# Squares added in three slots of their own, the y1 buffer cleared three slots on, mixing from a tile's second slot

## What was changed

The three additions of a norm's squares are put into slots counted back from the norm's own: in part A the first comes three slots before it, the second one slot before, and the last two (`acc`, `zqs`, now `add_third`) in the slot of the norm; all stand at the start of their slot, ahead of the product and the scan. The squares of the upper half go with them. In part B the additions keep their slots and order, but for the norm of its last tile but one, which comes one slot sooner. The y1 buffer is cleared in slot 45 and not in 42, and the first `y1` loads are issued in slot 46 and not in 43. The mixing for the next tile begins in the second slot of a tile and not in the first.

```diff
-STAT_AT.update({T + t: NU + 8 * t + 11 for t in range(T - 1)})
+STAT_AT.update({T + t: NU + 8 * t + (11 if t < T - 2 else 10) for t in range(T - 1)})
...
-        SQ_AT.setdefault(max(free + k // 2, UIDX[(t, 2 * k + 1)] + 2), []).append((t, k))
+        SQ_AT.setdefault(max(free, UIDX[(t, 2 * k + 1)] + 2) if k < 2 else STAT_AT[t] - 5 + k, []).append((t, k))
...
-    ADD1_AT[max(free, UIDX[(t, 3)] + 2)] = t
-    ADD2_AT[max(free + 2, UIDX[(t, 7)] + 2)] = t
+    ADD1_AT[STAT_AT[t] - 3] = t
+    ADD2_AT[STAT_AT[t] - 1] = t
+    ADD3_AT[STAT_AT[t]] = t
     if t < LAST:
         ADD1_AT[NU + 8 * t + 8] = T + t
-        ADD2_AT[NU + 8 * t + 10] = T + t
+        ADD2_AT[STAT_AT[T + t] - 1] = T + t
+        ADD3_AT[STAT_AT[T + t] - 1] = T + t
...
-        at = (2, 2, 3, 3, 4, 4, 5, 5) if t == 1 else (0, 1, 1, 2, 3, 3, 4, 5)
+        at = (2, 2, 3, 3, 4, 4, 5, 5) if t == 1 else (1, 2, 2, 3, 3, 4, 5, 5)
...
-                if s == 43:
+                if s == 46:
                     for k in range(NB):
                         load_y1(0, k)
...
-                if s == 42:
+                if s == 45:
                     g.wait_ge(s_st[3][0], 16)
                     g.wait_ge(s_st[3][1], 16)
                     g.memset(bass.AP(y1a, 0, [[NB * (N + 1), 128], [N + 1, NB]]), 0.0).then_inc(s_zero, 1)
...
                 v.tensor_tensor(out=zq[:, 0:2 * N], in0=zq[:, 0:2 * N], in1=zq[:, 2 * N:4 * N],
                                 op=ALU.add).then_inc(s_add2, 1)
+
+            def add_third(q):
                 v.wait_ge(s_add2, q + 1)
                 v.tensor_tensor(out=acc[:, :], in0=acc[:, :], in1=zq[:, 0:2 * N], op=ALU.add).then_inc(s_add3, 1)
...
             for s in range(END):
+                if s in ADD1_AT and s < NU + 8:
+                    add_first(ADD1_AT[s])
+                if s in ADD2_AT and s < NU + 8:
+                    add_second(ADD2_AT[s])
+                if s in ADD3_AT and s < NU + 8:
+                    add_third(ADD3_AT[s])
                 if s in Q_FIRST:
                     variance(Q_FIRST[s])
...
-                if s in ADD1_AT:
+                if s in ADD1_AT and s >= NU + 8:
                     add_first(ADD1_AT[s])
-                if s in ADD2_AT:
+                if s in ADD2_AT and s >= NU + 8:
                     add_second(ADD2_AT[s])
+                if s in ADD3_AT and s >= NU + 8:
+                    add_third(ADD3_AT[s])
```

More of the change, by code:

```diff
@@ L44 @@
 ADD2_AT = {}
+ADD3_AT = {}
 for t in range(T):
```

## What the kernel has to compute

```python
def reference(x, Wg, bg, Wv, bv, Wd, bd, W_r, W_k, W_v, mu_r, mu_k):   # x: 8 x 4096 x 1024
    # part A: gated linear scan over the sequence
    xs = sigmoid(x @ Wg + bg) * tanh(x @ Wv + bv)
    a = 0.001 + 0.998 * sigmoid(x @ Wd + bd)
    h = linear_scan(xs, a)                 # h[n] = a[n] * h[n-1] + xs[n]
    y = layernorm(x + h)                   # over the 1024 channels
    # part B: token mixing and a gated feed-forward
    y_prev = y shifted by one position, zeros first
    xr = mu_r * y + (1 - mu_r) * y_prev
    xk = mu_k * y + (1 - mu_k) * y_prev
    out = sigmoid(xr @ W_r.T) * (square(relu(xk @ W_k.T)) @ W_v.T)
    return layernorm(y + out)
```

## Where the time went without the edit

| | |
|---|---|
| time, median of 3 | 749.91 us (748.22 to 785.41) |
| the profiled execution's own time | 750.87 us |
| its span, slowest core / fastest core | 749.3 / 738.7 us |
| PE busy | 704.0 us (94%) |
| DVE busy | 487.7 us (65%) |
| ACT busy | 441.1 us (59%) |
| POOL busy | 373.9 us (50%) |
| chain that ended last | PE 68%, DVE 9%, DMA 7%, issue 7%, POOL 5% |

### Profiler output for the unedited kernel

One profiled execution on the slowest core, in us unless ns is written; L12 is line 12 of the kernel. 1 busy time (PEld: TensorE's weight loads), 2 busy tenths in 40 slices (PEclk: granted clock), 3 DMA queues, 4 the chain that ended last, 5 costly groups with the idle time before them and its releaser, 6 DMA issues.

```text
span 749.3 us, 12017 instructions; the slowest of 8 cores (738.7 to 749.3 us)
## 1 busy us (share of the span) xinstructions
PE 704.0 (94%) x3271; PEld 320.5 (43%) x3271; DVE 487.7 (65%) x485; ACT 441.1 (59%) x664; POOL 373.9 (50%) x384
## 2 busy tenths in 40 slices
PE   7799999999989979899999989999999999999984
PEld 2344444444434434344444434444444444444462
DVE  0235437767777838689978768385775938668277
ACT  1244445646546536476769494793948669394743
POOL 9154766768676838659570704316060341606133
PEclk9999999999999999999999999999999999999997
DMA  8999317566668669735133421506033060511123
GB/s 114 177 174 170 84 57 143 136 148 136 183 94 216 141 159 224 165 74 181 43 113 114 137 89 50 176 0 208 20 105 121 10 216 1 172 53 69 45 113 114
DMA packets 38993, 88.91 MB, mean 119 GB/s; under 512 B 3600, under 2 KB 5648, under 8 KB 37136
## 3 DMA queue, kind: packets, MB, share of 16 engines
q1 hardware_dynamic: 31152, 67.17, 28.5%
q0 software_dynamic: 7776, 20.97, 18.2%
HBM read 75.55 MB, written 33.55 MB: 146 GB/s over the span
## 4 chain that ended last, share of the span: by engine, by line
PE 68%; DVE 9%; DMA 7%; issue 7%; POOL 5%; ACT 2%; DVEq 1%; POOLq 0%; ACTq 0%; SPq 0%
PE b L770 39%; PE b L746 26%; DMA wdb<-wd 4%; DMA y1d<-y1a 2%; DVE acc L589 2%; DMA y1d<-z 2%; DVE zq L586 2%; POOL zs L333 1%; POOL aa L314 1%; POOL z L324 1%; DVE z L577 1%; PE psm L779 1%; PE b L804 1%; DVE zqs L593 1%; PE psq L781 1%
## 5 line engine op out<-in xcount | busy, mean ns | idle before, releaser
L561 DVE TENSOR_TENSOR_SCAN z<-aa,carry,sg 128x512 f32<-128x512 f32 x48 | 68.9, 1436 | 70.3 <-POOL carry L321 42.1
L770 PE MATMUL b<-kab,wob 128*128 128x512 bf16 x448 | 97.8, 379 | 0.0
L746 PE MATMUL b<-xbf,wvb 128*128 128x512 bf16 x376 | 90.1, 383 | 7.9 <-DVE sg L549 7.7
L339 POOL TENSOR_TENSOR r<-r,y1a 128x512 f32<-128x512 f32 x32 | 37.1, 1182 | 116.0 <-DVE r L624 116.0
L324 POOL TENSOR_TENSOR z<-z,xres 128x512 f32<-128x512 f32 x48 | 89.9, 1872 | 10.1 <-POOL carry L321 10.1
L746 PE MATMUL b<-xbf,wdb 128*128 128x512 bf16 x376 | 89.2, 380 | 1.8 <-DMA wdb<-wd 1.8
L746 PE MATMUL b<-xbf,wgb 128*128 128x512 bf16 x376 | 89.2, 380 | 1.2 <-DMA wgb<-wg 1.2
L314 POOL TENSOR_SCALAR aa<-aa 128x512 f32<-128x512 f32 x64 | 50.3, 786 | 77.5 <-ACT aa L409 75.3
L442 ACT ACTIVATE rl<-b 128x512 f32<-128x512 f32 x64 | 37.8, 592 | 77.9 <-PE b L770 71.3
L403 ACT ACTIVATE sg<-b,bpk_s 128x512 f32<-128x512 f32 x64 | 43.9, 687 | 58.9 <-PE b L746 21.7
L549 DVE TENSOR_TENSOR sg<-sg,b 128x512 f32<-128x512 f32 x64 | 43.5, 680 | 50.3 <-ACT b L406 50.3
(11 more groups left out here) (118 smaller groups left out, 1195.3 us busy)
## 6 DMA issues: line engine op xcount, KB each, us to landing
xres<-xt SPq DMA_DIRECT2D x64, 256.0 KB, 6.4
yt<-r SPq DMA_DIRECT2D x14, 1024.0 KB, 5.0
y1d<-z SPq DMA_DIRECT2D x12, 1024.0 KB, 5.3
z<-y1d SPq DMA_DIRECT2D x32, 256.5 KB, 5.7
y1a<-y1d SPq DMA_DIRECT2D x24, 256.5 KB, 6.1
xbf<-xt POOLq DMA_DIRECT2D x10, 512.0 KB, 11.5
wgb<-wg POOLq DMA_DIRECT2D x8, 256.0 KB, 36.4
wvb<-wv POOLq DMA_DIRECT2D x8, 256.0 KB, 39.2
```

What stands on the lines that cost most here:

```text
L339: g.tensor_tensor(out=zb, in0=zb, in1=y1now(t, k), op=ALU.add).then_inc(s_res, 1)
L561: v.tensor_tensor_scan(out=zcols(t, k, k + 1), data0=ring(aa, u, 2), data1=ring(sg, u, 2), initial=carry[:, k:k + 1], op0=ALU.mult, op1=AL ...
L746: mm = p.matmul(out=bank[b + gi][:, :], lhsT=wt(w, k, kc), rhs=blk(xin[t % 3], kc), start=(kc == 0), stop=(kc == NB - 1))
L770: mm = p.matmul(out=bank[gidx % 6][:, :], lhsT=wt(w, k, kc), rhs=blk(rhs, kc), start=(kc == 0), stop=(kc == NB - 1))
```

## Expected

TensorE, busy for 94% of the span, was taken to bound both parts, so only its waits could be won: 9 + 2 + 6 + 2.5 - 2.5 = 17 us, giving 733 us, with 725 to 743 us in 8 of 10 cases.

## Measured

About level: a run takes 0.31% more time than it did.

The changed kernel takes 751.07 us (median of 20 runs) against 749.03 us before (20 runs): 1.0031 times the time before, 95% interval 1.0020 to 1.0041. The forecast was 733 us. The profiled execution took 749.86 us, with a span of 748.3 us on the slowest core.

What follows compares the result with a forecast made beforehand.

Steps and rivals of the forecast that it cites:

- 9 of the 12.0 us: Part A: later clearing and additions spread over slots remove 9 of 12.0 us of TensorE's waits for the product `sg`.
- 2 us of `zqs`: Part A: 2 us of TensorE's waits for the summed squares `zqs` go along with those for the product.
- the norm of part A's last tile: End of part A: the last norm adds its squares behind the first mixes, some 2.5 us of new wait.
- 6 of 9 us: Part B: one mix fewer ahead on VectorE and less queue on ScalarE win about 6 of the 9 us left.
- that norm and the tail: Tail: the last-but-one norm a slot sooner clears the scaling from the gating's way, winning 2.5 us.
- 8.5 us: Part B and the tail: the forecast gain of both together.
- GpSimd, clearing later: Part A: three slots later tile 3's store has landed and the second goes ahead of the loads; part of the 9 us.
- The rival that the prediction named: Part A: additions heading slots push the product back, some 18 us over eight norms, about 760 us; no separate chance given.

Runs made afterwards that it cites:

- its repair: The changed kernel with part A's last two additions (acc, zqs) one slot sooner: 725.15 us, 0.9685 times the time before.

## Review

### Why the prediction was wrong

**The main cause.** The kernel took 751.07 us against 749.03 us before, and not 733 us, because a gain of some 19 us was eaten by a loss of some 24 us in part A. The change puts the last two additions of a norm's squares, `acc` and `zqs`, into the norm's own slot. VectorE runs its list in order and comes to that place late: it began these two additions from 1.25 us before to 2.73 us after TensorE had begun the norm's matmuls, and they take 2.1 to 3.5 us. At norms 1 to 6 they came behind a product and a scan that VectorE still owed to the slot before (at norms 5 and 6 a mix, too), at norm 7 behind four operations of two mixes. TensorE stood still for `zqs` at all seven: 21.2 us in part A where it had been 0.6 us. Three measurements show that it is this move. Made alone in the kernel before, it made the kernel 1.0282 times as long (1.0225 to 1.0339). With these two additions put one slot sooner in the changed kernel and all else left, it took 725.15 us, 0.9685 times the time before. And at the norm of tile 6 the wait was 3.35 us shorter where 3.55 us of product, scan and mix no longer stood ahead of the two additions. The Trainium skill (DVE: scalar operands, raw-bit mode, write accounting and state across instructions, section 5) states that VectorE's queue is one in-order queue; the trace agrees, with the additions at that norm behind a scan that ended at 359.86 us, though what they add was there at 357.25 us.

**The step that failed.** The prediction held that the additions, spread over slots, and the later clearing would free 9 of the 12.0 us that TensorE waited for the product `sg`, and 2 us of `zqs` with them. The waits for the product did go, all 12.0 us, though in part because TensorE was held for `zqs` instead: with the last two additions moved alone they fell to 2.7 us, while the kernel got slower. The 2 us of `zqs` were wrong in size and sign: only 0.62 us of these waits lay in part A, and the change made them 21.2 us. The spread was read as relief for the product, and not asked, norm by norm, when the last addition would end and when TensorE would want it. The prediction did ask this for the norm of part A's last tile, had the reason right (the first mixes ahead of the additions) and counted 2.5 us; it measured 3.14 us. For the six norms before it the forecast had no such term, and they made the other 18.1 us: the new slot takes away all the lead that the sum had, since in the kernel before `zqs` had waited for TensorE at six of these seven norms, by 0.25 to 10.2 us.

**What the wait cost beyond itself.** The change and its repair differ by 22.4 us between the norms of tile 0 and tile 7 (291.2 and 268.9 us), and by 16.6 us in waits (21.2 and 4.6 us). In this stretch neither kernel shows another wait of TensorE, so the rest, 5.8 us, is in the matmuls themselves. It fits those behind the waits: after the wait of 4.73 us two groups of 8 took 3.41 and 2.50 us and not 1.73 us each, 2.45 us in all, at a granted clock of 0.59 from 365 to 370 us. The first group's ratio, 3.41 to 1.73, is close to that of 2.4 to 1.2 GHz. The Trainium skill (TensorE: Matmul & The Clock Gate, "What's actually happening") gives these as the clock's two levels, and this case's traces agree, with a granted clock of 0.50 behind one wait (226 to 228 us with the two additions a slot sooner) and of 1.00 behind another (346 to 356 us in the same kernel). The prediction had no term for this, in either direction.

**The mixing.** The prediction had one mix fewer ahead of the additions in part B cover most of TensorE's waits there, 6 of 9 us. The direction was right and the size too small. The waits of part B's norms were 10.4 us, since nearly all of the 11.0 us lay there, and all of them went; the norm that comes a slot sooner got a new one of 0.78 us. The prediction put that norm and the tail at 2.5 us. By the two profiles the change won 11.3 us between norms 7 and 13, where the 6 us belong, and 2.3 us behind norm 13. The new mixing and the sooner norm alone, on the kernel before, brought 1.91% (734.51 us against 749.26), some 14 us where 8.5 us were forecast. Whether the mix less on VectorE or the shorter queue on ScalarE did it was not tried apart.

**The clearing.** That GpSimd, clearing later, would no longer stand before the store of tile 3 was right: alone this takes the kernel to 0.9936 of its time (0.9913 to 0.9958), about 5 us, and 6.4 of the 12.0 us of waits for the product go.

**The sum.** The three parts alone (the additions and squares of part A, the mixing with part B's sooner norm, the clearing with its loads) measure +3.17%, -1.91% and -0.64%, in all +0.6%; the whole change measures +0.31%, within what their intervals leave. So the small difference is not that of a change that does little: it is a gain of about 19 us and a loss of about 24 us. The rival that the prediction named, additions at the head of a slot that push the product back, did not come: TensorE waits for no product, neither in the changed kernel nor with the last two additions a slot sooner. It had the loss in part A, but by another path. With those two additions a slot sooner the same change is worth some 24 us, more than the 17 us forecast. Another suspect was that ScalarE stands 23.3 us before the third square, for the first addition. With that addition a slot sooner the wait was gone and the time the same, 750.52 us.

**What stays open.** Whether spreading the additions is worth anything in itself. With the last two a slot sooner, the stretch between the norms of tile 0 and tile 7 took 268.9 us, and with the additions in their old slots and the later clearing alone 268.1 us: 5.6 us of waits for the product are gone there, and 4.6 us for `zqs` have come. The times speak for a gain of half a per cent (0.9685 against 0.9809 x 0.9936 = 0.9746, the product of what the mixing and the clearing measured alone). This was not tried apart.

### What to carry to other kernels

When work of an in-order engine is moved to a later slot, find for every consumer the time at which it wants the result and what the engine will still have to run ahead of it at that place; slots of the same number on two engines are not at the same time, and the lag is read from the timeline. A result that lies ready before its consumer wants it is slack, and a smoother schedule can spend it. A wait that has gone from the list is no gain by itself: the consumer may now stand still for another result of the same engine.

### What the runs showed of the hardware

TensorE's granted clock fell behind some short waits, and how long the wait was did not decide it. In the changed kernel with the two additions a slot sooner, one wait of 1.92 us at the norm of tile 3 was enough: the group of 8 behind it took 3.26 us to the next (225.27 to 228.53 us) and the granted clock was 0.50 from 226 to 228 us, while the 1.38 us at the norm of tile 6 left the group at 1.73 us.

```profile
224.93 0.38 PE L794 MATMUL psq<-zqs,ones 128*128 128x512 bf16 x1 [1.92 <-DVE zqs L598]
225.27 3.47 PE L759 MATMUL b<-xbf,wgb 128*128 128x512 bf16 x8
228.53 2.04 PE L759 MATMUL b<-xbf,wvb 128*128 128x512 bf16 x8
```

In the kernel before, five waits of 1.35 to 1.85 us in part B left it alone, and one of 2.40 us did not (0.70 from 445 to 450 us). But with the additions and squares of part A moved alone, a wait of 3.00 us in part B left it at 1.00 from 466 to 473 us:

```profile
465.98 0.38 PE L794 MATMUL psq<-zqs,ones 128*128 128x512 bf16 x1 [3.00 <-DVE zqs L598]
466.20 7.07 PE L783 MATMUL b<-xrb,wrb 128*128 128x512 bf16 x32
```

Waits of 2.30 us (the mixing and the sooner norm alone, at 312.73 us) and 2.46 us (the last two additions moved alone, at 267.61 us) left it at 1.00 too. What else decides is not shown here.
